# A mixture-of-experts stage on one core: who splits the routed weights, how many experts ahead, and a re-ordered router

## The diff under test

- `routed`: GpSimd alone makes both halves of every expert's weights, quarter by quarter, from one staging buffer, into a ring of four slots, up to three experts ahead. The loops of ScalarE and VectorE hold only the work of the tiles, and run over all tiles in one loop.
- Gates: TensorE multiplies the 16 gate columns (as the stationary side) with 512 tokens at a time, and turns the 16x512 result back; before, 16 columns moved past 128 tokens. The first transposes wait for no load, the first product for that of the gate weights only.
- Router: the four best come from the eight-maximum instruction and a running sum over ties, in place of 16 rounds of comparisons. The sums over token tiles are made by TensorE. The weights of the picks and the table of tiles are computed after the slots, between blocks of the shared expert.
- Shared expert: GpSimd takes 4 blocks in place of 6. The results of a chunk stay in PSUM until VectorE adds them, one block into the next chunk, once that chunk is scattered; the copy for the first chunk is gone.
- The scatter is drained after every eight DMAs (before: sixteen). `combine` has four gather buffers in place of six.

```diff
-RING = 3
+RING = 4
...
-    POOL_BLOCKS = NB
+    POOL_BLOCKS = 4
...
+                def gate_turn(i):
+                    c, k = divmod(i, KC)
+                    wait_for(pe, s_raw, i - KC + 1)
+                    for j in range(TPC):
+                        mm = pe.transpose(b_y[k][:, j * P:(j + 1) * P], acc[:, c * TPC + j, k * P:(k + 1) * P], ident[:, :])
                     mm.then_inc(s_turned, 1)
 
-                def gate_logits(n):
-                    pe.wait_ge(s_raw, n + 1)
-                    for k in range(KC):
-                        mm = pe.matmul(b_logits[:, n * E:(n + 1) * E], raw[:, n % RAWS, k * P:(k + 1) * P], gateT[:, k, :],
-                                       start=(k == 0), stop=(k == KC - 1))
-                    mm.then_inc(s_gl, 1)
+                def gate_logits(i):
+                    c, k = divmod(i, KC)
+                    if k == 0:
+                        wait_for(pe, s_lgc, c - 1)
+                    pe.wait_ge(s_raw, i + 1)
+                    pe.matmul(bank[2 + c % 2][0:E, :], gateT[:, k, :], raw[:, i % RAWS, :],
+                              start=(k == 0), stop=(k == KC - 1)).then_inc(s_gl, 1)
+
+                def logits_back(c):
+                    pe.wait_ge(s_lgc, c + 1)
+                    for j in range(TPC):
+                        n = c * TPC + j
+                        mm = pe.transpose(b_logits[:, n * E:(n + 1) * E], logitT[:, j * P:(j + 1) * P], ident[0:E, 0:E])
+                    mm.then_inc(s_gb, 1)
...
-                        if q == 0 and c == 1:
-                            pe.wait_ge(s_yc, i + 1)
-                        elif q == 0 and c == 2:
-                            pe.wait_ge(s_yadd, i + 1)
+                        if q == 0 and c:
+                            pe.wait_ge(s_yadd, (c - 1) * TPC + i + 1)
...
+                def counts():
+                    pe.wait_ge(s_pick, 1)
+                    picks = pickedb[:, :, :].rearrange("p n e -> p (n e)")
+                    pe.matmul(b_count, trib[:, 0, :], picks, start=True, stop=False)
+                    for m in range(1, NT):
+                        pe.matmul(b_count[:, m * E:NT * E], trib[:, 1, :], picks[:, 0:(NT - m) * E], start=False,
+                                  stop=(m == NT - 1))
+                    for m in range(NT):
+                        mm = pe.matmul(b_load, trib[:, 1, :], picks[:, m * E:(m + 1) * E], start=(m == 0),
+                                       stop=(m == NT - 1))
+                    mm.then_inc(s_count, 1)
...
-                    if (n + 1) % TPC == 0:
-                        pool.wait_ge(s_scat[n // TPC], 16 * PICK * TPC)
+                    if n % 2:
+                        pool.wait_ge(s_scat[n // TPC], 16 * PICK * (n % TPC + 1))
...
-                for o in range(E):
-                    other = choice[:, :, o:o + 1]
-                    if o + 1 < E:
-                        dve.tensor_tensor(cmp[:, :, o + 1:E], other.to_broadcast([P, NT, E - o - 1]),
-                                          choice[:, :, o + 1:E], ALU.is_ge).then_inc(s_r, 1)
-                        count[0] += 1
-                    if o:
-                        dve.tensor_tensor(cmp[:, :, 0:o], other.to_broadcast([P, NT, o]),
-                                          choice[:, :, 0:o], ALU.is_gt).then_inc(s_r, 1)
-                        count[0] += 1
-
-                    dve.memset(cmp[:, :, o:o + 1], 0.0).then_inc(s_r, 1)
+                for n in range(NT):
                     count[0] += 1
-                    dve.wait_ge(s_r, count[0])
-                    then(dve.tensor_tensor(rank[:, :, :], rank[:, :, :], cmp[:, :, :], ALU.add))
-                then(dve.tensor_scalar(picked[:, :, :], rank[:, :, :], float(PICK), None, ALU.is_lt))
-                dve.tensor_copy(pickedb[:, :, :], picked[:, :, :]).then_inc(s_pick, 1)
-
-                then(dve.tensor_tensor(sig[:, :, :], sig[:, :, :], picked[:, :, :], ALU.mult))
-                then(dve.tensor_reduce(csum[:, :], sig[:, :, :], AX.X, ALU.add))
-                then(dve.reciprocal(csum[:, :], csum[:, :]))
-                then(dve.tensor_tensor(sig[:, :, :], sig[:, :, :], csum[:, :].unsqueeze(2).to_broadcast([P, NT, E]),
-                                       ALU.mult))
+                    dve.max(best[:, n, :], choice[:, n, :]).then_inc(s_r, 1)
+                dve.wait_ge(s_r, count[0])
...
+                    then(dve.scalar_tensor_tensor(halves[k % 2][:, :, :], place, float(k + 1), slotf[:, :, :],
+                                                  ALU.is_equal, ALU.mult))
+                    then(dve.tensor_reduce(slot4[:, :, k:k + 1], halves[k % 2][:, :, :], AX.X, ALU.add))
...
+                def add_shared(c):
+                    dve.wait_ge(s_scat[c], 16 * TPC * PICK)
                     for i in range(TPC):
                         n = c * TPC + i
-                        dve.wait_ge(s_scat[c], 16 * TPC * PICK)
                         dve.wait_ge(s_y, n + 1)
                         dve.tensor_tensor(acc[:, n, :], acc[:, n, :], b_y[i][:, :], ALU.add).then_inc(s_yadd, 1)
...
+                    if c and q == 0:
+                        add_shared(c - 1)
+                    if c == 1 and q == 0:
+                        shares()
+                    if c == 1 and q in (1, 2):
+                        weights((2 * q - 2, 2 * q - 1))
+                    if c == 1 and q == 3:
+                        first_tiles()
+                add_shared(EARLY - 1)
...
+                pool.memset(spare[:, :], 0.0).then_inc(s_w, QUARTERS)
+                for f in range(1, LAST + 1):
+                    if f >= RING:
+                        free_at = first_of(pool, f - RING + 1)
+                        pool.wait_ge(s_dn, free_at)
+                        pool.tensor_tensor(spare[:, 0:1], spare[:, 1:2], spare[:, 1:2], ALU.add)
+                    for q in range(QUARTERS):
+                        done = (f - 1) * QUARTERS + q + 1
+                        staged_in(pool, f, q)
+                        pool.tensor_copy(whi[:, f % RING, quarter(q)], staged[:, quarter(q)]).then_inc(s_hi, 1)
+                        pool.wait_ge(s_hi, done)
+                        pool.tensor_tensor(wlo[:, f % RING, quarter(q)], staged[:, quarter(q)],
+                                           whi[:, f % RING, quarter(q)].bitcast(F32), ALU.subtract).then_inc(s_w, 1)
+                        if f < LAST:
+                            pool.wait_ge(s_w, QUARTERS + done)
+                            pool.dma_start(staged[:, quarter(q)], t["wexp"][f + 1, :, quarter(q)]).then_inc(st_in[q], 16)
...
-                    wait_for(pe, s_w, e * (QUARTERS - 1))
-                    wait_for(pe, s_w_dve, e)
+                    pe.wait_ge(s_w, (e + 1) * QUARTERS)
...
-                    split_high(act, act.copy, e + 1, "act", s_hi_act)
-                    with act.Fori(first_of(act, e), first_of(act, e + 1)) as g:
...
+                end = first_of(dve, E)
+                with dve.Fori(1, end) as g:
+                    h_low(g)
+                    dve.wait_ge(s_silu, g)
+                    dve.wait_ge(s_u3, g)
+                    dve.tensor_tensor(hid[:, :], gate[:, :], b_u3[:, 0:INTER], ALU.mult).then_inc(s_h, 1)
+                    x_low(g + 1)
+                h_low(end)
...
-        NG = 6
+        NG = 4
```

More of the change, by code:

```diff
@@ L945, in front @@
     NB = NSH * HB
-    POOL_BLOCKS = NB
+    POOL_BLOCKS = 4
     RAWS = 3
+    PAD = 8
     PIECES = 3 * QUARTERS
@@ L950, in front @@
     with st:
+        spare_hi, spare_lo = whi[:, 1, :], wlo[:, 1, :]
+        xhi, xlo = (spare_hi[:, j * KC * CH:(j + 1) * KC * CH].rearrange("p (k c) -> p k c", k=KC) for j in range(2))
+        hhi, hlo = (spare_lo[:, j * 2 * CH:(j + 1) * 2 * CH].rearrange("p (b c) -> p b c", b=2) for j in range(2))
         raw = sb("raw", [P, RAWS, CH], F32, st)
         gate, up3, hid = (raw[:, j, :] for j in range(RAWS))
-        shared = sb("shared", [P, TPC, HID], F32, st)
+        work = sb("work", [P, 3 * NT * E], F32, st)
+        choice, cmp, slotf = (work[:, j * NT * E:(j + 1) * NT * E].rearrange("p (n e) -> p n e", e=E) for j in range(3))
+        logitT = work[0:E, 0:CH]
+        byt = work[:, 0:MAXT * E // 2].bitcast(BF16).rearrange("p (t e) -> p t e", e=E)
         gateT = sb("gateT", [P, KC, E], F32, st)
@@ L956, in front @@
         sig = sb("sig", [P, NT, E], F32, st)
-        choice = sb("choice", [P, NT, E], F32, st)
         gbest = sb("gbest", [P, NT, G], F32, st)
-        cmp = sb("cmp", [P, NT, E], F32, st)
         grank = sb("grank", [P, NT, G], F32, st)
-        rank = sb("rank", [P, NT, E], F32, st)
-        picked = sb("picked", [P, NT, E], F32, st)
+        best = sb("best", [P, NT, 8], F32, st)
+        runs = [sb(f"runs{i}", [P, NT, PAD + E], F32, st) for i in range(3)]
         pickedb = sb("pickedb", [P, NT, E], BF16, st)
         trib = sb("trib", [P, 2, P], BF16, st)
-        tri = shared[:, 0, 0:2 * P].rearrange("p (a b) -> p a b", a=2)
```

(146 more changed lines are left out.)

190 lines of the change are left out of this document (49 added, 141 removed).

## What the kernel has to compute

```python
scores = jax.nn.sigmoid(xf @ gate_w.T)
original_scores = scores
scores = scores + expert_bias
sg = scores.reshape(T, G, E // G)
group_scores = sg.max(axis=-1)
...
_, idx = jax.lax.top_k(masked, TOPK)              # 4 of the 8 experts in the 2 best groups
w = jnp.take_along_axis(original_scores, idx, axis=1)
w = w / jnp.sum(w, axis=-1, keepdims=True)
cw = jnp.zeros((T, E), x.dtype).at[jnp.arange(T)[:, None], idx].add(w)
h = jax.nn.silu(jnp.einsum('td,edh->teh', xf, w1)) * jnp.einsum('td,edh->teh', xf, w3)
y = jnp.einsum('teh,ehd,te->td', h, w2, cw)
z = jax.nn.silu(xf @ sw1) * (xf @ sw3) @ sw2
return (y + z).reshape(b, s, d)
```

## The kernel as it stood

| quantity | value |
|---|---|
| median of 3 runs | 2431.6 us (2431.0 to 2435.21) |
| the profiled execution | 2432.4 us, its span 2430.6 us |
| TensorE busy | 2228.9 us (92%) |
| VectorE, ScalarE, GpSimd busy | 1408.2, 1166.5, 1343.3 us |
| attention ends, first load of `front` is issued | 1510.9 us |
| first transpose of the gates, after a wait of 14.4 us for the load of `ramp` | 1520.8 us |
| slots known, first scatter on GpSimd | 1640.9 us |
| last scatter issued | 1729.6 us |
| first low half of `routed` | 1742.0 us |
| first gather of `combine` | 2319.2 us |
| a scatter on GpSimd, start to start; a drain of them adds | 1.28 us; 2.2 us |

### Its profile

One profiled execution on the slowest core, in us unless ns is written; L12 is line 12 of the kernel. 1 busy time (PEld: TensorE's weight loads), 2 busy tenths in 40 slices (PEclk: granted clock), 3 DMA queues, 4 the chain that ended last, 5 costly groups with the idle time before them and its releaser, 6 DMA issues. The chain is left out here.

```text
span 2430.6 us, 45003 instructions
## 1 busy us (share of the span) xinstructions
PE 2228.9 (92%) x13203; PEld 2006.2 (83%) x13204; DVE 1408.2 (58%) x4707; ACT 1166.5 (48%) x3712; POOL 1343.3 (55%) x1934
## 2 busy tenths in 40 slices
PE   6899999999999999999999996989999999878763
PEld 4789998998998998998999995867799998768752
DVE  5677776676666666676767776282223323443256
ACT  2556665665665665665666665421233333333221
POOL 2876666666666665765766764437501103473376
PEclk8999999999999999999999999589999999989976
DMA  4500600000000000000000001214523324554356
GB/s 139 197 20 20 274 8 22 18 4 22 19 4 22 19 4 23 19 4 23 19 4 21 1 1 38 77 37 182 195 78 114 115 78 151 171 194 143 103 161 185
DMA packets 68600, 177.79 MB, mean 73 GB/s; under 512 B 11584, under 2 KB 15232, under 8 KB 68224
## 3 DMA queue, kind: packets, MB, share of 16 engines
q1 hardware_dynamic: 37184, 87.15, 11.0%
q0 software_dynamic: 18928, 67.01, 8.5%
q10 hardware_dynamic: 12240, 20.73, 2.3%
HBM read 107.74 MB, written 67.13 MB: 72 GB/s over the span
## 5 line engine op out<-in xcount | busy, mean ns | idle before, releaser
L771 POOL TENSOR_TENSOR cross<-nat,rope_tables 128x128 f32<-128x128 f32 x256 | 150.4, 588 | 434.6 <-DVE nat L633 434.6
L926 PE MATMUL bank<-whi,xT_lo 128*128 128x384 f32 x1024 | 370.9, 362 | 3.1 <-PEq L177 2.0
L927 PE MATMUL bank<-wlo,xT_hi 128*128 128x384 f32 x1024 | 348.7, 340 | 0.0
L928 PE MATMUL bank<-whi,xT_hi 128*128 128x384 f32 x1024 | 348.6, 340 | 0.0
L1480 POOL TENSOR_TENSOR ring_lo<-staged,ring_hi 128x1088 fp32r<-128x1088 f32 x48 | 121.2, 2539 | 402.3 <-ACT ring_hi L1442 398.2
L592 DVE TENSOR_TENSOR acc<-acc,bank 128x512 f32<-128x512 f32 x256 | 176.0, 687 | 230.1 <-PE bank L928 213.4
L705 ACT COPY probT<-bank 128x128 f32<-128x128 f32 (+3 forms) x256 | 109.2, 427 | 386.0 <-PE bank L542 385.9
L926 PE MATMUL bank<-ring_hi,xslo 128*128 128x352 f32 x600 | 205.5, 342 | 28.4 <-issue 27.0
L714 ACT ACTIVATE prob<-prob,nbias,rstd 128x256 f32<-128x256 f32 (+1 forms) x256 | 152.5, 596 | 103.1 <-DVE nbias L620 93.5
L926 PEld LDWEIGHTS bank<-whi,xT_lo 128*128 128x128 f32 x1024 | 196.3, 192 | 3.8 <-issue 2.3
L927 PEld LDWEIGHTS bank<-wlo,xT_hi 128*128 128x128 f32 x1024 | 196.8, 192 | 0.0
(11 more groups left out here) (290 smaller groups left out, 6291.2 us busy)
## 6 DMA issues: line engine op xcount, KB each, us to landing
staged<-in_wexp POOLq DMA_DIRECT2D x60, 544.0 KB, 5.0
slots_in<-zeros SPq DMA_DIRECT2D x41, 512.0 KB, 6.0
xslot<-slots_in SPq DMA_DIRECT2D x76, 256.0 KB, 2.7
slots_out<-yslot ACTq DMA_DIRECT2D x76, 256.0 KB, 2.0
wraw<-in_wh SPq DMA_DIRECT2D x16, 768.0 KB, 4.2
staged<-in_wexp SPq DMA_DIRECT2D x20, 544.0 KB, 3.8
slots_out<-zeros SPq DMA_DIRECT2D x9, 512.0 KB, 6.0
acc<-in_x SPq DMA_DIRECT2D x4, 1024.0 KB, 11.9
```

The source lines that it names most:

```text
L771: pool.tensor_tensor(cross[:, :, :], nat[:, a.two, :, 0:2 * ROT], sin, ALU.mult).then_inc(s_mult, 1)
L926: pe.matmul(out, wl_, xh_, start=first, stop=False)
L927: pe.matmul(out, wh_, xl_, start=False, stop=False)
L928: return pe.matmul(out, wh_, xh_, start=False, stop=last)
```

## Timing with the edit

The edit saved 2.7% of the run time.

The kernel after takes 2364.1 us (median of 10 runs, 2361.9 to 2365.4), before 2432.0 us (median of 10; the 2431.6 us above were the first 3 of these); the ratio is 0.9726, with a 95% interval of 0.9709 to 0.9744. The profiled execution has a span of 2362.6 us (before 2430.6).

What follows compares the result with a forecast made beforehand. The prediction took TensorE to bound most of the stretch from 1510.9 us on, and combine to stay bound by GpSimd's gathers. It summed 43 + 10 + 8 = 61 us of gain to 2370 us, range 2345 to 2400.

Steps and rivals of the forecast that it cites:

- the front: Ahead of the routed stage: savings on the picks and first load, less the charged costs, were counted as 8 us of gain.
- Late weights of short experts: Routed stage: about 41 us lost where experts of one tile follow each other; TensorE should gain 40 to 45 us.
- the wait that is left: Routed stage: TensorE should still wait some 7 us for weights in the run of short experts.
- GpSimd's last split of an expert's weights: End of the routed stage: it should be done before TensorE is, so combine starts another 10 us earlier.
- The first load: Ahead of the gates: most of TensorE's wait of 14.4 us for the first load goes.
- The costs that were charged: In front: drains (9 us), summing matmuls (some 3 us) and a new wait (5 us or more) stand against the gains.
- Four more drains of the scatter: In front: draining the scatter four more times costs 9 us.
- the new wait: In front: the second chunk's down products wait for the first chunk's scatter, 5 us or more.
- The matmuls that sum over the token tiles: In front: the summing matmuls cost some 3 us.
- The picks: In front: TensorE's wait of 10.8 us for the picks goes.
- The strongest case against: Routed stage: GpSimd falls behind at every short expert, scatter comes later than the shared blocks, 2450 us; slower had chance 0.05.
- four buffers: In combine: it stays bound by GpSimd's gathers, so four buffers cost nothing.

## Looking back

### Why the prediction was right, and where its terms were wrong

**The main cause.** The kernel went from 2432.0 to 2364.1 us, ratio 0.9726 (0.9709 to 0.9744). The larger part, 38.4 us, came in the routed stage, and it hangs on GpSimd's lead: it now makes both halves of every expert's weights, and the fourth slot of the ring lets it be three experts ahead. With only two ahead and all else kept, the kernel took 2399.7 us and the stage 578.2 us, against 541.9 with three and 580.3 before. The rest, 30.5 us, came ahead of it, in the first load, the gates and the router. The prediction (2370 us, 2345 to 2400) was right in sign and size, but in part by luck: it put the routed stage at 53 us and the front at 8, and they were 38.4 and 30.5, so that two misses of opposite sign nearly cancelled.

**Late weights of short experts: right in mechanism, over-sized.** An expert is short when it has a single tile of 128 slots; a split makes the high and the low half of an expert's weights. The prediction took 41 us as lost before where such experts follow each other, and some 7 us of waiting as left; that makes 34, and yet it wrote 43 into the sum, with no row for the other 9. To this it added 10 us for GpSimd's last split of an expert's weights, which would end before TensorE does. Of the 10 us 8.9 came: `combine` began 8.7 us after TensorE's last tile in place of 17.6. In place of the 43 it was 29.5: waits for weights fell by 10.8 us (27.7 to 16.9), those for VectorE's low half of the hidden values by 9.2 (11.7 to 2.5), and TensorE's busy time for the same products by 9.1 (521.6 to 512.5), at a mean granted clock of 0.96 before and 0.97 after. The mis-sized term is the wait that is left: 16.9 us in two pieces for 7, with a clock of 0.80 in that window of 50 us. A split takes GpSimd 18.5 us (starts at 2040.3, 2058.8 and 2077.3 us), not 17: each quarter has 0.3 us of waiting and 0.58 us of issuing a load besides 1.10 and 2.53 us of work. With most of the high copy left out (14.9 us a split) the waits fell to 8.4 us and the kernel to 2354.9 us; then GpSimd stood 8.6 us for a free slot.

**Who splits, and how far ahead, belong together.** The prediction gave no term to taking the copies out of the loops of ScalarE and VectorE. With that done and two experts ahead the stage took 578.2 us, 2.1 less than before, but this is a balance: TensorE's waits for VectorE's low halves fell from 11.7 to 2.5 us, and its waits for weights rose from 27.7 to 43.2. Before, GpSimd had stood idle for 18.5, 2.7 and 38.6 us ahead of the subtractions that the three long waits for weights (6.4 us each) were for: it needed ScalarE's copies, made between tiles and one expert ahead. By that reading a fourth slot alone would have brought little, since nothing would have filled it earlier; it was not run.

**The gates: the step that was missing.** The prediction gave the front (first load, gates, router and shared expert) 8 us and wrote nothing for the new form of the gates' products, which move 512 tokens past 16 stationary gate columns in place of 16 columns past 128 tokens. The gates' stage became 13.7 us shorter. With the old form put back alone the kernel took 2376.2 us, and the stage 45.0 us against 31.7, at a granted clock of 0.50 (1.2 GHz) up to its end though TensorE was busy for 43.4 of the 45.0 us; in the new form the clock was 1.00 (2.4 GHz) some 5 us after the start. Which part of the form does it, the moving columns, the weight loads or the order of the transposes, was not run. The clock row was there to be read before: half speed and full busy time, for a stage of 45 us. The Trainium skill's page TensorE: Matmul & The Clock Gate, section What's actually happening, says that the gate is set by how busy the engine has been lately; the busy time that this profile shows doesn't tell the two forms apart (10.00 of 10.00 us in three windows in a row at a clock of 0.50).

**The first load: named but swallowed.** With the first transposes made to wait for all small loads again, TensorE idled 13.8 us in place of 4.6, and the kernel took 2372.2 us, 8.1 more. In the two main kernels this wait went from 14.4 to 4.6 us. The prediction counted most of the 14.4, and then charged 17 us of costs against it and the picks. Those costs, next, were the other term of the front that it had wrong.

**The costs that were charged.** Four more drains of the scatter were charged at 9 us. With the scatter drained after sixteen DMAs again, the stretch from the first transpose to the routed stage was 1.6 us shorter. The kernel took 2357.7 us, 6.5 less, with an interval that overlaps that of the kernel after; attention ended 3.5 us earlier in its profiled execution, ahead of the edited code, so the median doesn't settle the cost. GpSimd issued its last scatter at 1689.0 us, TensorE's last product of the stage ended near 1707.6, so the drains had 18 us of slack; only the one before the first chunk's end is seen, in the new wait for that chunk (4.3 us with it, 2.1 without). The new wait itself was forecast as 5 us or more and is 4.3 us. The matmuls that sum over the token tiles took 1.5 us in place of 3 (1576.9 to 1578.4 us).

**The picks.** The wait of 10.8 us fell to 0.3, as forecast. With the new wait for the first chunk against it, the shared expert's stretch became 7.0 us shorter. The picks have no slack: with the old rounds of comparisons in the new kernel TensorE waited 14.4 us for them, and the kernel took 2372.7 us, 8.6 more.

**The strongest case against, GpSimd behind at every short expert and 2450 us, didn't come,** because the long experts ahead of the short ones let it fill the ring: ahead of the five splits that it began between 1819 and 2041 us, GpSimd stood 8.3 to 81.8 us each for a free slot. In the routed stage TensorE didn't wait for weights before 2107 us.

Not settled: `combine` took the same 112 us with four buffers as with six, as forecast, but nothing was run on it.

### What to carry to other kernels

Where work units are uneven, and one engine prepares their data more slowly than the shortest unit is worked off, its lead decides what the short units wait (here 36.3 us between two and three experts ahead): count the run of short units, the time of one fill and the slots, one by one, and put the issue of its loads into the fill's time. Read the granted clock beside the busy share: a stage at full busy time and half clock is a term of the sum, and writing its products in another form may bring the clock back, as it did for the gates here. Before charging a cost to an engine, look for its slack at the point where the next engine waits.

### What the runs showed of the hardware

VectorE's small operations stretch to the length of GpSimd's. From the timeline of VectorE in the kernel after, with the same shape a few microseconds apart (start us, us):

```profile
1545.41 2.54 DVE L1316 TENSOR_TENSOR work<-gbest 128x48 f32<-128x48 f32 x1
1547.99 2.47 DVE L1318 TENSOR_TENSOR grank<-grank,work 128x48 f32<-128x48 f32 x1
...
1560.05 0.21 DVE L1321 TENSOR_TENSOR grank<-grank,work 128x48 f32<-128x48 f32 x1
```

and GpSimd at that time:

```profile
1545.34 7.54 POOL L1240 TENSOR_TENSOR ring_lo<-staged,ring_hi 128x1088 fp32r<-128x1088 f32 x3 [4.39 <-ACT ring_hi L1186]
```

GpSimd made three subtractions of 2.5 us each, and VectorE got one operation through in each: 2.5 us for what takes 0.21 alone. The Trainium skill's page SBUF — State Buffer, section Who interferes with whom, says that an instruction of VectorE with two inputs in SBUF contends with an instruction of GpSimd that reads SBUF, over a port pair that is an exclusive lock; the rows agree. So the router's length depends on what GpSimd does beside it: the 16 rounds of comparisons took VectorE 33 us in the kernel before, where GpSimd's last subtraction beside them ended at 1602.7 us, and 25 us when they were put back into the new kernel, where it ended at 1580.6 us.

The half clock of the old gates, over a stage of 45 us in which TensorE was busy for 43.4, told above, was the other surprise.
